# Two transformer layers: the second layer's attention by token halves, the Sinkhorn scaling of one half inside the attention steps of the other

## The diff under test

Layer 1's steps are reordered: step 0 is group 0 of half 0, step 1 group 0 of half 1, steps 2 to 8 are groups 1 to 7 of half 0, and steps 9 to 15 groups 1 to 7 of half 1. Groups 1 to 7 are therefore loaded and split twice, in every step. Step 9, the bridge, first projects out half 0, then centres and turns its tiles, makes their mixing logits from unpadded weights (24 columns) and projects the next queries and keys in between. Steps 10 to 15 also carry half 0's 50 iterations of scaling on VectorE (five times nine, then five), as operations of four tiles between the softmax work, with a restart through the logarithm in each step. After the last step only half 1 is left to scale, in two operations of two tiles per level. ScalarE and TensorE mix tiles 0 to 3 meanwhile, and afterwards tile 6 and, with GpSimd's products, tile 7; VectorE mixes tiles 4 and 5. The layer norm's scale is applied behind the products, through the logits and the mixing matrix. Layer 0 keeps its order.

```diff
+BRIDGE, QUIET_STEPS, PER_STEP, LAST_STEP = 9, 5, 9, 5
+HALF0_START, HALF0_ROUND = 5, 6 * PER_STEP + 3
+def half_in_layer1(s):
+    return 1 if s == 1 or s >= BRIDGE else 0
...
+            def bridge_halves(a, st):
...
+                project_out(a, lambda j: bank(h, j))
+                for i in range(2):
+                    pe.wait_ge(a["o_added"], s * 4 - 4 + i + 1)
+                    queries(i)
+                turn_centred(0)
+                pe.wait_ge(a["vt_out"], s + 1)
+                turn_centred(1)
+                turn_centred(2)
+                pe.wait_ge(zc_out, 3)
+                queries(2)
+                pe.wait_ge(mix_in, 16)
+                pe.wait_ge(a["qk_read"], s * 5 + 6)
+                for t in range(3):
+                    mix_logits(t)
+                pe.wait_ge(a["o_added"], s * 4)
+                queries(3)
+                pe.wait_ge(a["qk_read"], s * 5 + 7)
+                turn_centred(3)
+                mix_logits(3)
+                queries(GH)
...
# ScalarE, in a step
-                early_wo = isinstance(g, int) and g == GROUPS - 1
-                if h == 0 and early_wo:
+                early_wo = not first and (last_group or layer_of(a))
+                if st.fresh and not last and early_wo:
                     act.wait_ge(a["op_ready"], s * 4)
-                    split_hi(wo_raw, wo_hi, wo_in, n_wo + 1 + layer_of(a), wo_hi_done)
+                    split_hi(wo_raw, wo_hi, wo_in, st.o + 1 + layer_of(a), wo_hi_done)
...
# GpSimd, in a step
+                    if st.fresh_after and not last_group:
+                        split_lo(wq_raw, wq_hi, wq_lo, wq_hi_done, st.n_next + 2, wq_lo_done)
+                        split_lo(wk_raw, wk_hi, wk_lo, wk_hi_done, st.n_next + 2, wk_lo_done)
+                    if st.fresh_next:
+                        split_lo(wv_raw, wv_hi, wv_lo, wv_hi_done, st.n_next + 1, wv_lo_done)
+                    if st.fresh:
+                        split_lo(wo_raw, wo_hi, wo_lo, wo_hi_done, st.o + 1, wo_lo_done)
...
# VectorE
+            def scale_half0(base, start, count):
+
+                t, k = T[:, first_half], K[:, first_half]
+                for n in range(start, start + count):
+                    side = n // 3 % 2
+                    dve.wait_ge(half0_order, base + n)
+                    if n % 3 == 0:
+                        over_other = over_cols if side else over_rows
+                        dve.tensor_tensor(t, k, over_other(fac[:, 1 - side, first_half]), ALU.mult).then_inc(half0_order, 1)
+                    elif n % 3 == 1:
+                        dve.tensor_reduce(red[:, side, first_half], turned(t) if side else t, AX.X, ALU.add).then_inc(half0_order, 1)
+                    else:
+                        dve.reciprocal(fac[:, side, first_half], red[:, side, first_half]).then_inc(half0_order, 1)
...
                 if first:
                     values_low()
-                turn_some((0, 1))
...
-                turn_probs()
+                scale(0, 3)
+                turn_some((0,))
+                scale(3, 2)
+                turn_some((1,))
+                scale(5, 1)
+                turn_probs(6, (1, 6))
                 turn_some((2,))
-                probs_t_low()
-                turn_some((3, 4))
+                scale(13, 1)
+                probs_t_low(14, (1, 3))
+                turn_some((3,))
+                scale(18, 7)
+                turn_some((4,))
+                scale(25, 1)
                 if not first:
                     values_low()
+                scale(26, 1)
...
+                if not first:
+                    for i, (start, count) in enumerate(((27, 1), (28, 8), (36, 8), (44, 6))):
+                        add_out(a, s, h, st.h_prev, (i,))
+                        scale(start, count)
+                o_low(50, 1)
...
# VectorE after the last step (quarter(h): two tiles of half 1)
                     level(sink_order, base + 3 * side, sink_order,
-                          lambda h: dve.tensor_tensor(halves(T, h), halves(K, h), over_other(halves(fac[:, 1 - side], h)), ALU.mult))
+                          lambda t: dve.tensor_tensor(T[:, t], K[:, t], over_other(fac[:, 1 - side, t]), ALU.mult))
...
-            for t in range(DVE_TILES):
+            for n, t in enumerate(DVE_TILES):
```

More of the change, by code:

```diff
@@ L8 @@
+from collections import namedtuple
 from contextlib import ExitStack
@@ L190, in bass_two_layers @@
             "o_added",
-        )} for layer in range(2)]
+        ) + (("masked", "qk_out", "qk_swapped", "qk_sin") if layer else ())} for layer in range(2)]
         def layer_of(a):
@@ L276, in bass_two_layers, with zc_nat, zc_t, streams @@
         table_bank = [ring[:, b, :] for b in (1, 2, 3, 4)]
[L277 to L287, removed]
+        z_nat_of = [q, rot, q, rot, q, wo_raw]
+        Z, T, K = sink_z[:], sink_t[:], sink_k[:]
+        mix_bank = [ring[:, b, :] for b in (4, 4, 4, 4, 2, 2, 3, 4)]
+        mix_bank_filled = (4, 4, 4, 4, 6, 6, 7, 8)
+        zc_bank = [ring[:, 2, :], ring[:, 3, :], ring[:, 0, :], ring[:, 5, :], scores[:, 0, :], scores[:, 1, :], ring[:, 0, :], ring[:, 5, :]]
+        half0_tiles = [cos[:, half(0)], sin[:, half(0)], bo_row[:]]
+        def zc_nat(t):
+            return wo_raw[:, t - HT, :] if t >= HT else half0_tiles[t % 3]
+        def zc_t(t):
+            return q[:, t - HT, :] if t >= HT else half0_tiles[t % 3]
+        def streams(t):
+            return (wq_raw, wo_raw)[t // HT][:, t % HT, :]
         base_bank_of = [ring[:, 4, :], ring[:, 5, :], scores[:, 0, :], scores[:, 1, :]] + [ring[:, b, :] for b in (2, 3, 0, 1)]
@@ new lines, in load_qk, with load_v, reload_wo @@
+            def load_qk(w, g):
+                for load in qkv_loads(1)[0:2]:
+                    load_w(*load, g, w + L1_SET)
+            def load_v(w, g):
+                load_w(*qkv_loads(1)[2], g, w + L1_SET)
+            def reload_wo(w, g):
+                sp.wait_ge(wo_lo_done, w + GROUPS)
+                load_wo(1, g)
+            load_qk(1, 1)
+            load_v(1, 1)
+            load_qk(2, 2)
+            with sp.Fori(1, GROUPS - 2) as i:
+                load_qk(i + 2, i + 2)
+                load_v(i + 1, i + 1)
+                reload_wo(i, i)
@@ new lines, in _ @@
+            load_qk(GROUPS, 1)
+            load_v(GROUPS - 1, GROUPS - 1)
+            reload_wo(GROUPS - 2, GROUPS - 2)
+            load_qk(GROUPS + 1, 2)
+            load_v(GROUPS, 1)
+            reload_wo(GROUPS - 1, GROUPS - 1)
+            with sp.Fori(1, GROUPS - 2) as i:
+                load_qk(i + (GROUPS + 1), i + 2)
+                load_v(i + GROUPS, i + 1)
+                reload_wo(i + (GROUPS - 1), i)
+            sp.wait_ge(wq_lo_done, L1_SET + 15)
+            sp.dma_start(wq_raw[:], wo_of[1][:, GROUPS - 1]).then_inc(wq_in, 16)
@@ L480, in turn_tables, with step @@
                 mm.then_inc(tables_ready, 1)
-            def step(a, g, h, first=False, last=False):
-                s = g * 2 + h
-                n = g + L1_SET * layer_of(a)
+            def step(a, st, first=False, last=False, bridge=False):
+                s, h = st.s, st.parity
                 tables_too = first and not layer_of(a)
@@ L545, in step @@
                     turn_values()
-                if not first and not last:
+                if not first and not last and not bridge:
                     pe.wait_ge(a["o_split"], s * 4)
[L548 to L551, removed]
+                    if st.new_o:
+                        pe.wait_ge(wo_hi_done, st.o_prev + 1)
+                        pe.wait_ge(wo_lo_done, st.o_prev + 1)
                     for i in range(HT):
@@ L567, in step @@
                     pe.wait_ge(cos_out, 2)
+                if bridge:
+                    pe.wait_ge(mix_order, HT)
                 for f in range(2):
@@ L618, in attention @@
                     first_projections(a)
[L619 to L625, removed]
+                if not layer:
+                    step(a, step_of_layer0(0, 0), first=True)
+                    step(a, step_of_layer0(0, 1))
+                    with pe.Fori(1, GROUPS - 1) as g:
+                        step(a, step_of_layer0(g, 0))
+                        step(a, step_of_layer0(g, 1))
+                    step(a, step_of_layer0(GROUPS - 1, 0))
+                    step(a, step_of_layer0(GROUPS - 1, 1), last=True)
+                else:
+                    step(a, step_of_layer1(0), first=True)
+                    for s in (1, 2, 3):
+                        step(a, step_of_layer1(s))
+                    with pe.Fori(2, 4) as i:
+                        step(a, step_of_layer1(i * 2, 4))
+                        step(a, step_of_layer1(i * 2 + 1, 5))
+                    step(a, step_of_layer1(8))
+                    step(a, step_of_layer1(BRIDGE), bridge=True)
+                    step(a, step_of_layer1(10))
+                    with pe.Fori(0, 2) as i:
+                        step(a, step_of_layer1(i * 2 + 11, 11))
```

(199 more changed lines are left out.)

544 lines of the change are left out of this document (324 added, 220 removed).

## The program it belongs to

```python
x = x + L0_xattn(layernorm(x), ctx)                     # 32 query heads, 8 groups of keys and values
x = x + L0_ffn(layernorm(x))                            # gated experts
x = x + L1_xattn(layernorm(x), ctx, ctx, pos, mask)     # the same, with rotary embedding and a mask, no biases
x = x + L1_ffn(layernorm(x))

def L1_ffn(x):                                          # 4 streams of 128 features, tau 0.1, 50 iterations
    x_norm = x * rsqrt(mean(x * x) + RMS_EPS)
    H_res = sinkhorn_log((x_norm @ W_res.T).reshape(B, T, 4, 4) + H_res_base)
    H_pre  = softmax(x_norm @ W_pre.T + H_pre_base)
    H_post = softmax(x_norm @ W_post.T + H_post_base)
    H_res = (1 - g) * I + g * H_res                     # g = sigmoid(gate)
    x_streams = x.reshape(B, T, 4, 128)
    y = einsum('btnc,btn->btc', x_streams, H_pre) @ W_branch
    return einsum('btij,btjc->btic', H_res, x_streams) + einsum('btc,btn->btnc', y, H_post)

def sinkhorn_log(logits):                               # 50 times, Z = logits / tau
    u = -logsumexp(Z + v[..., None, :], axis=-1)
    v = -logsumexp(Z + u[..., :, None], axis=-2)
    return exp(Z + u[..., :, None] + v[..., None, :])   # after the last
```

## Baseline

| what | value |
|---|---|
| median of 3 runs | 1230.27 us |
| profiled execution, its own time | 1230.01 us |
| span of the profile | 1228.2 us |
| busy, share of the span: TensorE, VectorE, ScalarE, GpSimd | 92%, 61%, 40%, 41% |
| 640 to 1080 us (440 us in layer 1's steps): TensorE, VectorE, ScalarE, GpSimd busy | 439.69, 266.75, 189.82, 281.85 us |
| 1110 to 1185 us (scaling): TensorE, VectorE busy | 28.85, 70.37 us |
| chain that ended last: TensorE, VectorE, GpSimd | 84%, 10%, 3% |

### One profiled run, no edit

The page is one execution under the profiler, slowest core; times in us unless marked ns, Lnnn a source line. Parts: engine busy times, 40 slices in busy tenths (PEclk is TensorE's granted clock), DMA queues, the critical chain, the costliest instruction groups (busy, mean ns, idle before and its releaser), DMA issues.

```text
span 1228.2 us, 19437 instructions
## 1 busy us (share of the span) xinstructions
PE 1125.3 (92%) x7016; PEld 888.7 (72%) x7016; DVE 748.4 (61%) x1793; ACT 491.2 (40%) x854; POOL 506.1 (41%) x335
## 2 busy tenths in 40 slices
PE   6999999999999999999989999999999999986404
PEld 5778888788888888787768888888888888775101
DVE  6654545454545454766665665655665656588998
ACT  4533333333333332423554444344444344347105
POOL 4632222222222130432685757575757575600002
PEclk9999999999999999999989999999999999998757
DMA  9120202020202020200220202020101100000001
GB/s 292 35 87 1 86 0 85 0 85 0 85 0 85 0 77 1 70 1 1 86 78 9 78 9 77 9 72 14 55 30 35 50 17 20 3 1 1 0 0 69
DMA packets 44311, 52.34 MB, mean 43 GB/s; under 512 B 6640, under 2 KB 23664, under 8 KB 44272
## 3 DMA queue, kind: packets, MB, share of 16 engines
q1 hardware_dynamic: 43312, 50.76, 12.7%
q0 software_dynamic: 384, 1.05, 0.4%
q10 hardware_dynamic: 576, 0.02, 0.0%
HBM read 49.72 MB, written 2.10 MB: 42 GB/s over the span
## 4 chain that ended last, share of the span: by engine, by line
PE 84%; DVE 10%; POOL 3%; issue 1%; ACT 1%; DMA 1%; DVEq 0%; SPq 0%; ACTq 0%; POOLq 0%
PE ring L415 24%; PE ring L417 24%; PE ring L416 24%; PE scores L500 5%; PE ring L574 4%; DVE rot L1497 2%; DVE rot L1493 2%; DVE rot L1495 2%; PE ring L514 1%; POOL rot L1049 1%; POOL wo_lo L1025 1%; PE scores L434 1%; DMA rot<-in_ctx_t 1%; DVE ring L1538 1%; POOL q L1052 1%
## 5 line engine op out<-in xcount | busy, mean ns | idle before, releaser
L415 PE MATMUL ring<-wo_hi,o_hi 128*128 128x512 f32 x512 | 203.7, 398 | 4.6 <-DVE o_lo L1266 4.0
L415 PE MATMUL ring<-z_hi,wq_hi 128*128 128x512 f32 x512 | 200.5, 392 | 1.9 <-DVE z_lo L1188 1.9
L417 PE MATMUL ring<-wo_hi,o_lo 128*128 128x512 f32 x512 | 200.5, 392 | 0.0
L417 PE MATMUL ring<-z_hi,wq_lo 128*128 128x512 f32 x512 | 200.0, 391 | 0.0
L416 PE MATMUL ring<-z_lo,wq_hi 128*128 128x512 f32 x512 | 199.9, 390 | 0.0
L416 PE MATMUL ring<-wo_lo,o_hi 128*128 128x512 f32 x512 | 199.8, 390 | 0.0
L1206 DVE TENSOR_TENSOR x<-ring,x 128x512 f32<-128x512 f32 x128 | 87.8, 688 | 160.0 <-PE ring L417 158.4
L1066 POOL TENSOR_TENSOR probs<-probs,row_inv_sb 128x512 f32<-128x512 f32 x64 | 65.9, 1051 | 269.8 <-DVE row_inv_sb L1242 269.7
L856 ACT ACTIVATE o_hi<-ring 128x512 fp32r<-128x512 f32 x128 | 66.0, 603 | 234.2 <-PE ring L574 234.2
L1025 POOL TENSOR_TENSOR wo_lo<-wo_raw,wo_hi 128x2048 fp32r<-128x2048 f32 x16 | 73.8, 4612 | 99.0 <-ACT wo_hi L753 99.0
L415 PEld LDWEIGHTS ring<-wo_hi,o_hi 128*128 128x128 f32 x512 | 96.6, 189 | 24.6 <-DVE o_lo L1266 4.4
(11 more groups left out here) (259 smaller groups left out, 2079.6 us busy)
## 6 DMA issues: line engine op xcount, KB each, us to landing
wq_raw<-in_wq SPq DMA_DIRECT2D x16, 1024.0 KB, 7.1
wo_raw<-in_wo SPq DMA_DIRECT2D x16, 1024.0 KB, 5.3
wk_raw<-in_wkv SPq DMA_DIRECT2D x8, 256.0 KB, 5.8
wv_raw<-in_wkv SPq DMA_DIRECT2D x8, 256.0 KB, 2.6
wk_raw<-in_wk SPq DMA_DIRECT2D x8, 256.0 KB, 7.4
wv_raw<-in_wv SPq DMA_DIRECT2D x8, 256.0 KB, 2.6
out_x<-x SPq DMA_DIRECT2D x8, 256.0 KB, 2.2
rot<-in_ctx_t SPq DMA_DIRECT2D x4, 256.0 KB, 5.9
```

Of the source, the lines that this page charges most:

```text
L415: pe.matmul(dst, hi_a[c], hi_b[c], start=(c == 0), stop=False)
L417: last = pe.matmul(dst, lo_a[c], hi_b[c], start=False, stop=stop and c == n - 1)
```

## Expected

TensorE was taken to pace layer 1's attention steps and a VectorE chain the end. Savings of 31 us less 23 us added, with placement perhaps hiding more, gave 8 to 15 us faster: 1217 us, range 1199 to 1234.

## Timing with the edit

Run time went up by 3.8%.

The changed kernel took 1277.44 us (median of four runs, 1276.34 to 1277.81) against 1230.76 (median of four): 1.0382 times the time before, 95% interval 1.0362 to 1.0402. One run of the kernel before, at 1475.62 us, is far off its others, and the ratio leaves it out. The changed kernel is 47 us slower; 1217 us had been forecast.

The account below looks back on a forecast made before the run.

Parts of the forecast that it names:

- 54 operations at 0.23 to 0.27 us: In five steps, nine iterations of half 0 with waits: 34 us instead of 31.45, adding 12 to 13 us over five.
- The way to the other side: Dependent operations push out the softmax chain: 38 us steps, bridge 12 us longer, about 1250 us; over 2% slower 0.07.
- The bridge: In the bridge step, queries and keys are projected last, leaving their rotation open before the next scores: 5 us added.
- The last step: The last step holds 30 more dependent operations of half 0's scaling and grows by 4 us.
- Splitting the weights in every step: Adds about 6 us of GpSimd work, which had some 20 of 31 us busy; counted as 1 us.
- The end: After the last `o_hi`, a shorter start, smaller scaling operations and fewer tiles mixed on VectorE save 31 us together.
- from the last `o_lo` to the first level: Start of the end: no half 0 preparation, half 1's logits tile by tile; 29.1 us becomes 19, 10 saved.
- scaling: At the end, operations of 32 instead of 64 elements save about 0.26 us of 1.73 per iteration, 13 us.
- mixing and storing: At the end, VectorE mixes two tiles instead of four, saving 8.3 us.

## Afterwards

### Why the prediction was wrong

**Main cause.** The kernel became slower because the multiplications of half 0's scaling read two SBUF tensors and were placed where GpSimd is at work: one that starts inside a GpSimd operation waits for that operation to end. In the changed kernel 100 of them took 75.9 us, 759 ns each, up to 3.86 us, where the same kind of operation took about 0.22 us before, with GpSimd idle; the five steps with nine iterations each grew from 31.45 us to about 41. With the multiplications alone replaced by operations of one SBUF input four of these steps took 32.1 to 32.5 us, and the kernel 1235.55 us instead of 1277.44. With GpSimd's two large splits of each step cut into quarters, and nothing else changed, it took 1254.25. The Trainium skill, SBUF — State Buffer, section "Who interferes with whom", states that a VectorE instruction with two SBUF inputs contends with a GpSimd instruction that reads SBUF, and that tensor_reduce never contends on trn2. The same page, section "SBUF: two separate sides", states that whichever of the two starts first holds the shared port pair for its whole instruction, while the other is blocked. The traces agree: multiplications that began inside a split ended 0.09 us behind it, and reductions took 237 ns beside multiplications at 759.

**The step that failed: 54 operations at 0.23 to 0.27 us in a step of 31.45 us.** The prediction put nine iterations of six operations into each of five steps and took their price from the end of the kernel, where VectorE scales and GpSimd has nothing to do, and moved it into steps in which GpSimd is busy 26 of 41 us. It expected these five steps to grow by 12 to 13 us; they grew by 49.4. The wait for GpSimd, 41.9 us of the measured time, was a term that the sum did not have. Its count of VectorE's own work was if anything high: it counted 33 us in a step, and with the waiting taken away VectorE was busy 29.89 us and the step took 32.09. Without any iterations the kernel took 1229.98 us, so the iterations' own work cost 5.6 us, at most 9.4 if a wait left over in that run is allowed for, against 16 to 17 counted (12 to 13 in the five steps and 4 in the last).

**The trace of the kernel before already showed the wait.** Its subtraction of the row maxima reads two SBUF tensors. Two such operations of 128x512 take 1.28 us while GpSimd is idle, and 2.87 us when the first starts inside GpSimd's split of the output weights:

```profile
879.46 4.62 POOL L1025 TENSOR_TENSOR wo_lo<-wo_raw,wo_hi 128x2048 fp32r<-128x2048 f32 x1 [4.74 <-ACT wo_hi L753]
882.36 2.87 DVE L1233 TENSOR_TENSOR probs<-probs,row_max_sb 128x512 f32<-128x512 f32 x2
913.78 1.28 DVE L1233 TENSOR_TENSOR probs<-probs,row_max_sb 128x512 f32<-128x512 f32 x2
```

Over the whole of that trace this operation's median is 681 ns and its longest 4312.

**The way to the other side was seen as a size, not as a mechanism.** The prediction named steps of 38 us and a bridge 12 us longer as the strongest way to a slower kernel, 1250 us, and gave it little weight. Both came, and larger: 41 and 15.5 us. But it put the longer steps down to the chain of dependent operations, and with that chain in place and only the wait gone the steps took 32.1 to 32.5 us.

**The bridge: 5 us predicted, 15.5 measured.** The bridge is the step that turns from half 0 to half 1. The 5 us stood for the rotation of queries and keys, which are projected last there. The changed kernel's trace shows three things besides. TensorE spends about 6 us on 16 turning and 32 logit matmul instructions. It stands idle for 1.6 us before the third query projection and 1.5 us before the last tile's logits (both for ScalarE's copies of turned tiles), and for 3.0 us before the values product (for VectorE's logits). And the granted clock, 1.00 from 895 to 912 us, was 0.67 from 912.9 to 923, in part at the level of 1.2 GHz, after the first two of these waits: the key projection's matmuls took 529 to 580 ns on average instead of 390. An estimate from the same trace: its 12 matmuls took 4.4 us and the values product 2.9, where a later step has them at 2.7 and 1.6, so the lower clock cost about 3 us. The three together make about 15 us, which leaves little for the rotation; no run separates them.

**The last step: 4 us predicted, 4.9 measured.** Right in size, though not all of it is scaling: without iterations the step still grew by 2.1 us.

**Splitting the weights in every step: 1 us.** Right in size ahead of the bridge: the step from 846.07 to 877.52 us kept 31.45 us, and the whole stretch up to the bridge grew by 1.4. Behind it the cost may be larger: with the iterations left out four steps took 0.77 us more than 31.45 each, and in three of them TensorE waited 1.0 us for GpSimd's split of the values' weights. And GpSimd's 6 us more per step are among what the multiplications ran into, so the term was not as separate as it was booked.

**The end: 31 us saved predicted, 23.4 measured.** The three parts are cut a little differently from the prediction's, which put 29.1 and 96.7 us before the change into the first two (its first two marks lie 2 to 3 us earlier):

| part | predicted | before, us | after, us | measured |
|---|---|---|---|---|
| from the last `o_lo` to the first level | 10 | 27.9 | 23.8 | 4.1 |
| scaling | 13 | 94.8 | 80.6 | 14.2 |
| mixing and storing | 8.3 | 19.8 | 14.7 | 5.1 |

The 10 us of the first part had been set without a row behind them. Smaller operations did shorten the scaling: 189 to 197 ns instead of 218 to 231, and the chain of 50 iterations by 15%. The start gained less, since half 1's tiles now pass one by one through add, statistics, turning, copy and logits, with TensorE waiting and its granted clock at 0.78 in that stretch. In the mixing VectorE indeed finished two tiles in 8.4 us, but the end was then set by TensorE, which adds the eight terms of the other two tiles, the first three in 1.7 to 2.1 us each, at a granted clock of 0.73 in that stretch, and the last five in 0.86, until 1272.43.

With 31 less 23 the prediction had 8 us to gain, and its 1217 us counted on some 5 more that placement would hide. Had the multiplications not waited, the balance would have been 1235.55 against 1230.90, still 0.4% slower: the bridge and the smaller gain at the end had eaten it up.

### What to carry to other kernels

Before work is moved to where it "fits", price it beside what the other engines do there. For VectorE this means: list the operations with two SBUF inputs, and the GpSimd operations that run at the time, since each can wait for one of these to end. If they must meet, bring one input to PSUM or use a form with one SBUF input, or cut GpSimd's operations short: quarters gave back 23 of 42 us here. No run here moved an input to PSUM; the adds that had one there kept their 0.69 us. And a small operation whose longest time is many times its median may be waiting, though the profile counts it as busy, as the multiplications here did (226 ns median, 3857 longest): min, median and max tell what a busy share hides.

### What the runs showed of the hardware

- A VectorE operation with two SBUF inputs that starts while a GpSimd operation is under way waits for that one operation, not for GpSimd's queue: with the 128x2048 splits in four pieces the longest multiplication fell from 3.86 to 1.23 us.
- Who waits: two SBUF inputs. `x<-ring,x` and `rot<-ring,cos`, with one input in PSUM, kept 0.69 us beside GpSimd's work. Even the restart's 128x32 tensor_tensor, 0.15 us in the changed kernel, took 2.67 us (median) in the kernel without iterations, where it started inside a split.
- TensorE pays twice for a stall of VectorE. In each of the changed kernel's five steps it stood idle about 7 us (7.34 up to 1007.67) ahead of the projection of the values. Behind that idle time its matmuls started 0.43 us apart (the level of 1.2 GHz) up to 1011.68, and 0.23 us apart from 1012.06 on. The granted clock of the step was 0.92; with one-input multiplications it was 1.00.
